# Filler products on TensorE behind three stages and behind each job of the mixed opening

## The chip, the cores and the metric

The kernel runs on one core of one Trainium2 chip. The metric is the device time of one execution in microseconds (us), the median of several runs. TensorE (PE in the profile) runs at one of two clock levels, 2.4 GHz or 1.2 GHz; the profile gives what was granted as a share of the full level, so 1.00 or 0.50 for a stretch at one level.

## What is computed

One decoder layer in float32 for 8 sequences of 512 tokens of width 256, with a context of 1601 tokens of width 128 for each sequence. The reference, cut to its three residual branches:

```python
x = x + latent_attention(layernorm(x))        # 16 heads of 64, keys and values from a latent of 64, causal
x = x + mixed_attention(layernorm(x), ctx)    # 16 heads of 16: causal self attention plus cross attention
x = x + mixture_of_experts(layernorm(x))      # 7 experts and a no-op, two per token, 512 slots per expert

# inside mixed_attention
y = softmax(causal(q @ k.T * scale)) @ v
y = y + softmax(qc @ kc.T * scale) @ vc       # qc from x, kc and vc from the context
return y.reshape(B, T, C) @ Wp + bp
```

## The kernel before

The program runs stage by stage. Each stage is a block with one instruction stream per engine, and the engines meet at its end: `prepare`, `latent_stage`, `latent_attention`, `cross_stage`, `mixed_attention`, `route_stage`, `expert_stage`. Intermediate tensors go through DRAM between stages, so a stage ends when its last stores have landed and the next one starts with loads.

`latent_stage` projects the queries and the latent of each sequence in three products per term (`three_passes`, lines 154 to 158). These are products of 128 rows (the contraction, the partitions of both operands) on 32-bit tiles of type F32R, with up to 512 columns. `latent_attention` runs 64 steps, one for a pair of heads of a sequence. Its last work on TensorE is `values` and `sums` of step 63 (lines 771 and 780). `cross_stage` projects eight sequences; its SyncE stream already issues the loads for step 0 of the next stage into the tiles `d_qs`, `d_ks`, `d_qc` and `d_kc`, before its last sequence. TensorE ends with the value projection (L1130).

`mixed_attention` has 32 steps, one for four heads of a sequence. Heads have width 16. To get float32 precision out of F32R products, the high and low parts are stacked: 48 rows carry the product (16 high, 16 high, 16 low) and a 49th adds the row maximum. Two heads lie on partitions 0 to 63, two on 64 to 127 (`half(a, rows)`), so a product of 48 or 49 rows works on one half of the rows, and two products on different halves can run beside each other.

In each step the maxima for the step after it are made first, by "jobs". A job is one product (`make(number)`) into one of three ring slots of the PSUM tile `pM`; VectorE (`read`) or, for the jobs called "rise", ScalarE (`positive_part`) reads the slot; job n waits until the reader of job n-3 is done. The families are `both` and `self` (causal self scores, 12 jobs), `cross`, `rise` and `leap` (the context's keys in blocks of 512, 48 jobs), `tail` (the last 66 keys, four products each, 4 jobs) and `turn` (a transpose of the maxima, 128 rows). In a step, the jobs lie between the scores (`scores`, L1512, 49 rows) and the values (`values`, L1530, 128 rows and 17 columns, four heads beside each other). For step 0 nothing has made the maxima, so the stage has an opening: 65 jobs one after another, 12 of the self family, one turn, 48 of the cross family in eight rounds of six, and four tails. VectorE sets two more key buffers (memsets, L1397) between the turn and its first cross reduction. The scores of step 0 follow. The PSUM tile `pS` is not used in the opening.

Of the kernel before, what the change touches and what calls it, by code (L numbers as in the profile page):

```python
# [14 lines left out]
P = 128  # L15
B, S, D = 8, 512, 256
DC = D // P
TT = S // P
# [64 lines left out]
def batches(engine, body):  # L83

    body(0)
    with engine.Fori(1, B) as b:
        body(b)


def slotted_steps(engine, count, slots, body):  # L90


    for n in range(slots):
        body(n, n, slots)
    with engine.Fori(1, count // slots - 1) as m:
        for k in range(slots):
            body(m * slots + k, k, slots)
    for k in range(slots):
        body(count - slots + k, k, slots - 1 - k)
# [219 lines left out]
def latent_stage(nc, g, i):  # L319


    with ExitStack() as ctx:
# [12 lines left out]
        pL = r.ps("a_pL", [P, S])  # L335
        pV = r.ps("a_pV", [P, TT, P])
        pQ = r.ps("a_pQ", [P, 4, S])
        x_in, chain_s, xn_ready, tr_done, x_high, x_low = (r.sem(n) for n in (
            "a_x_in", "a_chain", "a_xn_ready", "a_tr_done", "a_x_high", "a_x_low"))
# [4 lines left out]
        JOBS = PAIRS + 1  # L344
# [116 lines left out]
        @block.tensor  # L461
        def _(pe):
            def turn(b):
                at_least(pe, xn_ready, b)
                at_least(pe, x_low, b * DC)
                transpose_tokens(nc, xn, g["ident"], pT).then_inc(tr_done, 1)

            turn(0)

            def batch(b, k, follow):  # L470
                pe.wait_ge(x_low, b * DC + DC)
                at_least(pe, low, b * JOBS - JOBS + 1)
                for d in range(DC):
                    last = three_passes(nc, pL[:, :], (g["ddh"][:, d, :, :], g["ddl"][:, d, :, :]), (xh[k][:, d, :], xl[k][:, d, :]),
                                        d == 0, d == DC - 1)
                last.then_inc(lat_done, 1)
                for q in range(PAIRS):
                    if q == VALUES_AT:
                        pe.wait_ge(whole_ready, b + 1)
                        at_least(pe, v_ready, b)  # L480
                        for t in range(TT):
                            last = nc.tensor.transpose(pV[:, t, :], whole[:, t * P:(t + 1) * P], g["ident"][:, :])
                        last.then_inc(v_done, 1)
                    if q == TURN_AT and follow:
                        turn(b + 1)

                    at_least(pe, low, b * JOBS + q - 2 if q >= 4 else b * JOBS + q - 3)
                    for d in range(DC):
                        cols = slice(q * P, (q + 1) * P)
                        last = three_passes(nc, pQ[:, q % 4, :], (g["wth"][:, d, cols], g["wtl"][:, d, cols]),  # L490
                                            (xh[k][:, d, :], xl[k][:, d, :]), d == 0, d == DC - 1)
                    last.then_inc(q_done, 1)

            slotted_steps(pe, B, K, batch)


def latent_attention(nc, g):
# [4 lines left out]
    with ExitStack() as ctx:  # L502
# [32 lines left out]
        STEPS = B * PAIRS  # L535
# [186 lines left out]
        def _(pe):  # L722
# [52 lines left out]
            def sums(it, k):  # L775
                pe.wait_ge(acc_done, it * ADDS + ADDS)
                at_least(pe, rec_done, PIECES * it)
                for lo, hi, src in ((0, P, prob[k % 2][:, 0, :, 0:P]), (P, S, acc[k % 2][:, :, :])):
                    for h in range(2):
                        last = nc.tensor.matmul(pY[h * LD:(h + 1) * LD, 1, lo:hi], g["ones"][:, 0:LD], src[:, h, :],  # L780
                                                start=True, stop=True)
                last.then_inc(sums_done, 1)
# [27 lines left out]
            for j in range(TT - 2, TT):  # L810
                values(STEPS - 1, K - 1, j)
            sums(STEPS - 1, K - 1)


def stack_parts(sp, dst, parts, it, sem):
# [27 lines left out]
def cross_stage(nc, g, i):  # L843


    with ExitStack() as ctx:
# [226 lines left out]
        @block.tensor  # L1073
        def _(pe):
            pe.wait_ge(interleaved, 2)
            def batch(b):
                for n, job in enumerate(jobs):
                    if n >= 4:
                        freed(pe, b, n - 4)
                    if n == 0:  # L1080
                        at_least(pe, c_in, b * 32 + 32)
                        at_least(pe, low, b * NSPL)
                        at_least(pe, vals, b * NVAL)
                    slot = pJ[:, n % 4, :]
                    if job[0] == "ctx":
                        for q in range(4):
                            t = job[1] * 4 + q
                            if t < CT:
                                rows = P if t < CT - 1 else LAST
                                last = nc.tensor.transpose(slot[:, q * P:q * P + rows], c[0:rows, t, :], g["ident"][0:rows, 0:rows])  # L1090
                        last.then_inc(job_done, 1)
                    if n == OUTPUT_AT:

                        at_least(pe, z_in, b * 16 + 16)
                        at_least(pe, xn_ready, b)
                        for t in range(TT):
                            for q in range(PAIRS):
                                last = nc.tensor.matmul(pO[:, t, :], z[:, q, t * P:(t + 1) * P], g["wvo"][:, q, :],
                                                        start=q == 0, stop=q == PAIRS - 1)
                        last.then_inc(o_done, 1)  # L1100
                    if job[0] == "key":
                        at_least(pe, ctr, b * NCTX + NCTX)
                        lo, wd = NCOL[job[2]]
                        nc.tensor.matmul(slot[:, 0:wd], g["xWck"][:, job[1] * P:(job[1] + 1) * P], cT[:, lo:lo + wd],
                                         start=True, stop=True).then_inc(job_done, 1)
                    if job[0] == "cval":
                        for a in range(2):
                            t = 2 * job[1] + a
                            if t < CT:
                                rows = P if t < CT - 1 else LAST  # L1110
                                last = nc.tensor.matmul(slot[0:rows, a * D:(a + 1) * D], cT[:, t * P:t * P + rows], wcv[:, :],
                                                        start=True, stop=True)
                        last.then_inc(job_done, 1)
                    if n == TURN_AT:
                        at_least(pe, xn_ready, b + 1)
                        at_least(pe, xnT_ready, b * DC)
                        transpose_tokens(nc, xn, g["ident"], pT).then_inc(tr_done, 1)
                    if job == ("split", 0, 0):
                        at_least(pe, xnT_ready, b * DC + DC)
                    if job[0] == "split":  # L1120
                        wt = g[("xWq", "xWk", "xWcq")[job[1]]]
                        for d in range(DC):
                            last = nc.tensor.matmul(slot, wt[:, d, job[2] * P:(job[2] + 1) * P], xnT[:, d, :],
                                                    start=d == 0, stop=d == DC - 1)
                        last.then_inc(job_done, 1)
                    if job[0] == "val":
                        for a in range(2):
                            t = 2 * job[1] + a
                            for d in range(DC):
                                last = nc.tensor.matmul(slot[:, a * D:(a + 1) * D], xnT[:, d, t * P:(t + 1) * P], wv[:, d, :],  # L1130
                                                        start=d == 0, stop=d == DC - 1)
                        last.then_inc(job_done, 1)

            batches(pe, batch)


def mixed_attention(nc, g):
# [5 lines left out]
    with ExitStack() as ctx:  # L1143
# [302 lines left out]
        def _(pe):  # L1446
# [69 lines left out]
            def values(it, c):  # L1516
# [14 lines left out]
                                            prob[0:n, prob_slot(it, c), h, lo:S], start=j == 0, stop=c in (TT - 1, CH - 1))  # L1531
                last.then_inc(pv_done, 1)

            for number in opening:
                make(number)
            for it in range(STEPS):
                for c in range(CH):
                    scores(it, c, 0)
                    for number in before[it, c]:
                        make(number)  # L1540
                    scores(it, c, 1)
                    for number in between[it, c]:
                        make(number)
                    if c > 0:
                        values(it, c - 1)
                    elif it > 0:
                        values(it - 1, CH - 1)
                    for number in after[it, c]:
                        make(number)
# [625 lines left out]
```

## Time and profile before

| | us |
|---|---|
| median of 3 runs | 2922.75 (2917.15 to 2923.72) |
| profiled execution | 2921.84 |
| its span | 2920.1 |
| TensorE busy | 2654.8 (91%) |
| VectorE busy | 2087.4 (71%) |
| ScalarE busy | 1589.7 (54%) |
| mean granted clock of TensorE | 0.954 |

The profile lists, for each stretch of time, how long each engine was busy and the clock that was granted to TensorE. In the lists of instructions a row gives the start, the duration, the engine, the line of the code, the operation, the output and its inputs by name, and the shapes: `48*128 48x512` is a product of 48 rows with 128 weight columns and 512 streamed columns. Products are pipelined, so the record of one is longer than the time until the next can start.

### The profile page before, as it was taken

The numbers are of one execution on the slowest core, as the hardware profiler recorded it, in microseconds if no ns is written. First come the engines' busy times: TensorE is split into PE (matmuls) and PEld (weight loads), VectorE is DVE, ScalarE is ACT, GpSimd is POOL, SyncE is SP. The second block draws the span as 40 slices with busy tenths as digits, with TensorE's granted clock in tenths as the row PEclk, the third lists the DMA queues.
The fourth block names the chain that finished last, engine by engine and source line by source line (L and its number), as shares of the span: only waits on it lengthen the run. The fifth ranks groups of instructions, "written<-read, shape, count | busy, mean of one in ns | idle before, by whom it ended". The sixth has DMA issues, their size and how long they took to land. (4 is left out here: it accounts for less than half of the span.)

```text
span 2920.1 us, 45974 instructions
## 1 busy us (share of the span) xinstructions
PE 2654.8 (91%) x16002; PEld 1512.9 (52%) x16002; DVE 2087.4 (71%) x5551; ACT 1589.7 (54%) x2136; POOL 783.1 (27%) x996
## 2 busy tenths in 40 slices
PE   6879999999689897999999999999999999965598
PEld 5656666665466664444444444444444444354487
DVE  5758888887344537788888888888888888557454
ACT  3424344444122222778878878878878878820232
POOL 1027777778100001111111111111111111115322
PEclk9979999999899997899999999999999999976799
DMA  7865444443568686334424424423433423042253
GB/s 237 314 223 138 134 132 135 136 130 98 201 228 293 233 287 182 75 60 82 80 57 81 81 61 76 87 59 72 87 62 69 87 64 67 5 137 79 62 130 65
DMA packets 217860, 356.57 MB, mean 122 GB/s; under 512 B 53365, under 2 KB 103827, under 8 KB 217528
## 3 DMA queue, kind: packets, MB, share of 16 engines
q1 hardware_dynamic: 199800, 325.58, 41.9%
q0 software_dynamic: 8640, 11.58, 1.9%
q10 hardware_dynamic: 9216, 16.78, 1.5%
q8 instruction: 117, 1.92, 0.3%
q14 instruction: 87, 0.71, 0.1%
HBM read 209.10 MB, written 148.64 MB: 123 GB/s over the span
## 5 line engine op out<-in xcount | busy, mean ns | idle before, releaser
L1433 ACT ACTIVATE d_prob<-d_pS 128x1024 f32<-128x1024 f32 (+4 forms) x1088 | 1004.2, 958 | 275.5 <-PE d_pS L1512 271.2
L1362 DVE TENSOR_REDUCE d_part<-d_pM 128x1 f32<-128x512 f32 x1008 | 655.4, 686 | 64.7 <-PE d_pM L1483 48.5
L1530 PE MATMUL d_pY<-d_prob,d_v 128*17 128x512 f32 (+4 forms) x4352 | 545.0, 573 | 0.7 <-ACT d_prob L1433 0.6
L1483 PE MATMUL d_pM<-d_kc,d_qc 48*128 48x512 f32 x1272 | 514.8, 451 | 11.3 <-DVE d_mean L1390 6.2
L1512 PE MATMUL d_pS<-d_qc,d_kc 49*128 49x512 f32 (+1 forms) x1664 | 486.3, 448 | 14.2 <-ACT d_prob L1433 14.2
L1483 PEld LDWEIGHTS d_pM<-d_kc,d_qc 48*128 48x128 f32 x1272 | 224.2, 189 | 243.9 <-DVE d_part L1362 116.3
L708 ACT ACTIVATE b_prob<-b_pS 128x1024 f32<-128x1024 f32 (+3 forms) x256 | 179.9, 704 | 308.9 <-PE b_pS L761 306.9
L1298 POOL TENSOR_TENSOR d_kd<-d_kc 128x1024 fp32r<-128x1024 f32 x32 | 76.7, 2396 | 846.2 <-DMA d_kc<-c1h 461.2
L675 DVE RECIPROCAL b_rec<-b_pY 128x128 f32<-128x128 f32 x256 | 243.1, 953 | 75.8 <-PE b_pY L780 75.8
L1309 POOL TENSOR_SCALAR_AFFINE_SELECT d_prob<-d_prob 128x256 f32<-128x256 f32 x256 | 104.0, 406 | 707.7 <-ACT d_prob L1433 707.6
L1342 DVE CUSTOM_DVE_ANT_0 d_larger<-d_pM,d_future 128x384 f32<-128x384 f32 (+3 forms) x512 | 228.0, 488 | 78.8 <-PE d_pM L1471 40.7
L1512 PEld LDWEIGHTS d_pS<-d_qc,d_kc 49*128 49x128 f32 (+1 forms) x1664 | 224.5, 182 | 68.3 <-ACT d_prob L1433 57.0
L655 DVE CUSTOM_DVE_ANT_0 b_masked<-b_pM,b_future 128x128 f32<-128x128 f32 (+3 forms) x512 | 223.0, 460 | 28.3 <-PE b_pM L742 21.9
L1367 DVE CUSTOM_DVE_ANT_0 d_larger<-d_pM,d_rise 128x512 f32<-128x512 f32 x264 | 181.3, 687 | 6.5 <-PE d_pM L1483 2.9
L760 PE MATMUL b_pS<-b_q,b_k 128*128 128x512 f32 (+3 forms) x512 | 180.9, 354 | 0.0
L1423 ACT ACTIVATE d_rise<-d_pM 128x512 f32<-128x512 f32 x264 | 158.2, 599 | 32.2 <-PE d_pM L1477 26.5
L771 PE MATMUL b_pY<-b_prob,b_v 128*64 128x512 f32 (+3 forms) x1024 | 166.3, 445 | 1.2 <-POOL b_prob L611 1.2
L1530 PEld LDWEIGHTS d_pY<-d_prob,d_v 128*17 128x17 f32 (+1 forms) x4352 | 88.4, 117 | 152.3 <-issue 130.8
L611 POOL TENSOR_SCALAR_AFFINE_SELECT b_prob<-b_prob 128x256 f32<-128x256 f32 x256 | 104.1, 407 | 234.9 <-ACT b_prob L708 234.8
L761 PE MATMUL b_pS<-b_q,b_k 97*128 97x512 f32 (+3 forms) x512 | 165.8, 325 | 0.0
L760 PEld LDWEIGHTS b_pS<-b_q,b_k 128*128 128x128 f32 x512 | 97.6, 191 | 75.8 <-issue 74.3
L622 POOL TENSOR_TENSOR b_acc<-b_acc,b_prob 128x512 f32<-128x512 f32 (+1 forms) x128 | 128.6, 1005 | 10.6
(259 smaller groups left out, 4414.7 us busy)
## 6 DMA issues: line engine op xcount, KB each, us to landing
b_q<-q0h SPq DMA_DIRECT2D x128, 256.0 KB, 4.0
d_kc<-c1h SPq DMA_DIRECT2D x128, 200.2 KB, 6.8
d_v<-v SPq DMA_DIRECT2D x32, 544.0 KB
q0h<-a_qh SPq DMA_DIRECT2D x16, 1024.0 KB, 4.7
q0l<-a_ql SPq DMA_DIRECT2D x16, 1024.0 KB, 7.4
b_q<-q0l SPq DMA_DIRECT2D x64, 256.0 KB, 4.1
z<-b_z ACTq DMA_DIRECT2D x64, 256.0 KB, 2.0
c_z<-z SPq DMA_DIRECT2D x8, 2048.0 KB, 10.6
```

What stands on the lines that cost most here:

```text
L655: return nc.vector.tensor_tensor_reduce(masked[:, slot, lo:hi], pM[:, slot, lo:hi], future[:, S - w:S], -1.0, FAR, ALU.add, ALU.min, out)
L675: nc.vector.reciprocal(rec[k % 2][:, part], pY[:, 1, part]).then_inc(rec_done, 1)
L708: nc.scalar.activation(prob[k % 2][:, j, :, P * j:S], pS[:, j % 2, :, P * j:S], ACT.Exp, scale=HD ** -0.5).then_inc(exp_done, 1)
L760: nc.tensor.matmul(out, k1[b][:, P * j:P * (j + 1)], q1[k][:, h, P * j:S], start=True, stop=False)
L771: last = nc.tensor.matmul(pY[h * LD:(h + 1) * LD, 0, P * j:S], v[keys(it)][:, j, :], prob[k % 2][:, j, h, P * j:S], start=j == 0, stop=j = ...
L1342: return nc.vector.tensor_tensor_reduce(larger[:, slot, lo:hi], pM[:, slot, lo:hi], future[:, S - w:S], -1.0, FAR, ALU.add, ALU.min, out)
L1362: nc.vector.tensor_reduce(part[k][:, c, n:n + 1], pM[:, slot, :], AX.X, ALU.max, negate=True).then_inc(job_read, 1)
L1367: nc.vector.tensor_tensor_reduce(larger[:, slot, :], pM[:, slot, :], rise[:, x % RISES, :], -1.0, FAR, ALU.add, ALU.min, part[k][:, c, 1:2 ...
L1433: nc.scalar.activation(prob[0:n, prob_slot(it, c), 2 * j:2 * j + 2, lo:S], pS[0:n, j, :, lo:S], ACT.Exp, scale=HW ** -0.5).then_inc(exp_do ...
L1483: nc.tensor.matmul(pM[:, slot, :], qc[k][half(a, PARTS), j, t * P:(t + 1) * P], kc[k][half(a, PARTS), j, n * S:(n + 1) * S], start=True, s ...
L1512: last = nc.tensor.matmul(pS[0:n, j, a, lo:S], keys[k][half(a, PARTS + 1), j, b * P:b * P + n], qry[k][half(a, PARTS + 1), j, lo:S], start ...
L1530: last = nc.tensor.matmul(pY[32 * h:32 * h + HW + 1, lo:S], v[k][0:n, c, :, h], prob[0:n, prob_slot(it, c), h, lo:S], start=j == 0, stop=c ...
```

## The change

Four runs of filler products are added to TensorE's stream. Their results are read by nobody. Each is a product of 128 rows, 128 weight columns and 512 streamed columns of type F32R.

```diff
@@ latent_stage, behind the last batch
             slotted_steps(pe, B, K, batch)
+            pe.wait_ge(low, (B - 1) * JOBS + 1)
+            for _ in range(28):
+                nc.tensor.matmul(pL[:, :], g["wth"][:, 0, 0:P], g["wth"][:, 1, 0:S], start=True, stop=True)
@@ latent_attention, behind the last sums
             sums(STEPS - 1, K - 1)
+            pe.wait_ge(exp_done, STEPS * TT)
+            for _ in range(20):
+                nc.tensor.matmul(pS[:, 0, 0, :], k1[keys(STEPS - 1)][:, 0:P], k1[keys(STEPS - 1)][:, 0:S], start=True, stop=True)
@@ cross_stage, behind the last batch
             batches(pe, batch)
+            pe.wait_ge(xn_ready, B)
+            pe.wait_ge(ones_set, 2)
+            pe.wait_ge(g["d_in_cross"], 16 * 2 * 2 * 3)
+            for _ in range(16):
+                nc.tensor.matmul(pO[:, 0:2, :].rearrange("p t d -> p (t d)"), g["d_kc"][:, 0, 0:P], g["d_kc"][:, 1, 0:S], start=True, stop=True)
@@ mixed_attention, the opening
+            def keep_clock(count):
+
+                for _ in range(count):
+                    nc.tensor.matmul(pS[:, 0, 0, :], kc[0][:, 0, 0:P], kc[0][:, 1, 0:S], start=True, stop=True)
+
+            pe.wait_ge(in_cross[0], 16 * LOADS)
             for number in opening:
                 make(number)
+                keep_clock(1)
```

## Rows read from the trace of the kernel before

**Rows 1.** The page: span, and granted clock in 40 equal slices (9 is 90% or more).

```profile
span 2920.1 us, 45974 instructions
...
PEclk9979999999899997899999999999999999976799
```

**Rows 2.** Table by stretch: length, busy us (instructions) of each engine, clock, DMA share, GB/s.

```profile
170.40:172.60 2.20, 0.00 (x0) 0.00 (x0) 0.69 (x1) 0.60 (x1) 0.00 (x0) 1.00 1.00 389
172.60:186.90 14.30, 0.00 (x0) 0.00 (x0) 5.08 (x8) 0.00 (x0) 0.00 (x0) 0.50 0.80 258
...
176.00:178.00 2.00, 0.00 (x0) 0.00 (x0) 0.00 (x0) 0.00 (x0) 0.00 (x0) 0.50 1.01 392
...
735.80:751.20 15.40, 1.09 (x4) 0.72 (x4) 0.00 (x0) 0.60 (x1) 8.51 (x11) 0.50 0.72 237
...
1126.60:1131.80 5.20, 0.00 (x0) 0.00 (x0) 0.76 (x2) 0.00 (x0) 0.00 (x0) 1.00 0.76 275
...
1143.00:1166.50 23.50, 21.13 (x45) 9.81 (x45) 19.04 (x44) 8.96 (x15) 2.36 (x1) 0.50 0.67 128
...
1168.60:1193.20 24.60, 24.60 (x115) 11.59 (x115) 14.71 (x40) 13.35 (x19) 3.25 (x8) 0.50 0.62 116
...
1231.10:1274.70 43.60, 42.88 (x295) 18.70 (x294) 36.35 (x92) 35.20 (x46) 6.96 (x11) 1.00 0.37 72
```

**Rows 3.** Instructions in order of time: first scores of steps 0 and 2; copies of self sums.

```profile
1168.63 0.77 PE L1512 MATMUL d_pS<-d_qs,d_ks 49*128 49x512 f32 x1
...
1231.18 0.62 ACT L1414 ACTIVATE d_y<-d_pY 128x512 f32<-128x512 f32 x1
...
1262.64 0.50 PE L1512 MATMUL d_pS<-d_qs,d_ks 49*128 49x512 f32 x1
...
1274.70 0.62 ACT L1414 ACTIVATE d_y<-d_pY 128x512 f32<-128x512 f32 x1
```

**Rows 4.** Instructions in order of time: VectorE in the opening, with its wait.

```profile
1154.73 0.69 DVE L1362 TENSOR_REDUCE d_part<-d_pM 128x1 f32<-128x512 f32 x1 [0.28 <-PE d_pM L1483]
```

**Rows 5.** Instructions in order of time: products of 128 rows in the latent stage.

```profile
32.17 0.63 PE L158 MATMUL a_pQ<-a_xh,wth 128*128 128x512 f32 x1
...
33.56 0.39 PE L157 MATMUL a_pQ<-a_xl,wth 128*128 128x512 f32 x1
33.79 0.39 PE L158 MATMUL a_pQ<-a_xh,wth 128*128 128x512 f32 x1
...
42.31 0.48 PE L156 MATMUL a_pQ<-a_xh,wtl 128*128 128x512 f32 x1
```

**Rows 6.** Instructions in order of time: the last stores of two stages, issued on SyncE.

```profile
172.24 0.51 SPq L385 DMA_DIRECT2D q0l<-a_ql  x1
...
1127.48 0.37 SPq L940 DMA_DIRECT2D v<-c_vx  x1
```

**Rows 7.** Instructions in order of time: job, values, job; lower clock, then full clock.

```profile
1178.59 0.73 PE L1483 MATMUL d_pM<-d_kc,d_qc 48*128 48x512 f32 x1
1179.25 1.06 PE L1530 MATMUL d_pY<-d_prob,d_v 128*17 128x256 f32 x8
1180.24 0.79 PE L1483 MATMUL d_pM<-d_kc,d_qc 48*128 48x512 f32 x1
...
1189.94 1.91 PE L1530 MATMUL d_pY<-d_prob,d_v 128*17 128x512 f32 x8
...
1285.44 0.49 PE L1483 MATMUL d_pM<-d_kc,d_qc 48*128 48x512 f32 x1
1285.86 1.07 PE L1530 MATMUL d_pY<-d_prob,d_v 128*17 128x512 f32 x8
1286.86 0.44 PE L1471 MATMUL d_pM<-d_ks,d_qs 48*128 48x384 f32 x1
```

**Rows 8.** Table by stretch, columns as in rows 2: the last step of the mixed stage.

```profile
2526.00:2528.00 2.00, 1.69 (x13) 0.46 (x5) 0.28 (x1) 2.00 (x4) 0.81 (x2) 0.96 0.00 0
2528.00:2530.00 2.00, 1.96 (x10) 0.31 (x10) 0.00 (x0) 1.31 (x2) 0.81 (x2) 0.50 0.02 4
```

## Prediction

> **What bounds the kernel now.** I read the page first, then the table by stage, then the rows of TensorE around each place where the filler goes. TensorE is busy nearly everywhere and its clock is granted in full in most slices; the slice near 1170 us shows 0.7 of it [rows 1]. The table shows where the clock is at its lower level (1.2 GHz of 2.4): behind the latent stage and the start of the latent attention, around the start of the cross stage, and from the start of the mixed stage at 1131.8 us through its whole opening and the first 24.6 us of step 0, where TensorE has no idle time at all [rows 2]. A usual step is set by TensorE too: 43.52 us from one copy of the self sums to the next, at full clock [rows 3], with TensorE busy 42.88 of 43.60 us [rows 2].
>
> In the opening, VectorE leads: it reads the products one after another, and waits up to 0.28 us for a product at two places in each six [rows 4]. From 1143.0 to 1166.5 us TensorE issues 45 products of 48 rows, 0.52 us apiece, and they overlap in pairs, one on each half of the rows [rows 2].
>
> **The change part by part.**
> *Behind the latent stage (28 products).* A product of 128 rows and 512 columns follows another of its kind by 0.23 us at full clock [rows 5], so 28 take 6.4 us from 170.4 to 176.8. The last store of the stage is issued at 172.24 [rows 6] and the DMA engines are at their full share up to 178 [rows 2], so the filler ends under it. TensorE then stands idle for the 10 us to 186.9, and before it needed only 2.3 us of idleness for the clock to fall to the lower level [rows 2]. The attention starts as slowly as now: 0. Were the cover gone, each product would cost its 0.23.
>
> *Behind the latent attention (20).* 4.5 us, from 732.3 to 736.8, under the reciprocals and the last stores. All TensorE work from 735.8 to 751.2 us is 1.09 us of transposes, at the lower clock [rows 2], and the long products start behind it, so 1 us of filler at the front of that stretch leaves the clock low at its end: again 0.
>
> *Behind the cross stage (16).* 3.6 us, from 1126.6 to 1130.2, under the store issued at 1127.48 [rows 6]; mixed work starts at 1131.9. Cost 0, at most 0.3 if TensorE arrives last at the stage's end. The clock now falls after 5.2 us of idleness, at the very start of the mixed stage [rows 2]; with 1.7 us of it the mixed stage starts at full clock. The waits in front of the three fillers are for events long past.
>
> *Behind each job of the opening (65).* This is the costly part. The jobs are products of 48 rows on one half of the rows; a filler uses all 128. The main loop has the same alternation, where the value products (128 rows, L1530) follow a job. At full clock the job of 0.49 us keeps the next full product back for 0.42 us, where its 512 columns take 0.21; and behind the value products the next job starts after 1.00 us. Their stream is 0.85 us of it: at the lower clock those of 512 columns have a record of 1.91 us and those of 256 one of 1.06, so 256 columns are 0.85, and 512 are the same at full clock. At the lower clock a job of 0.73 us keeps the next back for 0.66, that is its record less 0.07, and the way back costs 0.14 (0.99 for 0.85 of stream) [rows 7]. The overlap in pairs is lost as well. A job that stands between two fillers has the full record of 0.49 or 0.79, since its weights cannot be loaded early. So:
> - at full clock: job 0.42, filler 0.21 + 0.13 (I take somewhat less than the 1.00 - 0.85) + 0.09 for its own weights (0.48 against 0.39 in the rows of such a product [rows 5]) = 0.43; together 0.85 us;
> - at the lower clock: job 0.79 - 0.07 = 0.72, filler 0.43 + 0.14 + 0.13 = 0.70 (the 0.13 is my estimate between 0.09 and the 0.16 by which a job's 0.79 exceeds 0.63); together 1.42 us.
> Bounds: 1.13 (no load exposed: 0.43 + 0.13 + 0.43 + 0.14) and 1.50. Either way it is above the 0.52 us that a job takes now, so TensorE becomes the bound of the opening and VectorE's waits vanish into it.
>
> *Which clock.* The stage starts at full clock but works in a thin way: half of the products have 48 rows, and much of the time is spent in changes from one kind to the other. The rows that lie nearest speak against keeping the clock: in the last step it fell at the end of a stretch in which TensorE was busy 1.69 of 2.00 us, when nearly all its products were the scores' 49 rows and the last chunk's 65 [rows 8]; and there are two pauses besides, the 1.7 us at the start and the one in which VectorE sets the key buffers (two memsets) before its first cross reduction. Once low, it stayed low through the 24.6 us of step 0 at no idle time [rows 2]. So I take the lower clock from some 3 us into the stage, and no return in the opening.
>
> *Sum of the opening.* 12 jobs of the self family: 12 x 1.42, less 0.85 for those of 256 and 384 columns, 16.2; the turn 1.1; 48 jobs of 512 columns 68.2; four tails (four products of 66 columns each) 1.5 each, 6.0. That is 91.5 us, less 2.5 for the start at full clock: 89. Now it is 36.8 (from 1131.8, where TensorE's idle stretch ends [rows 2], to the first scores at 1168.63 [rows 3]). So +52 us. The main loop starts low as now: 0. SyncE's loads for step 1, and GpSimd's difference behind them, come earlier than they are needed and wait for nobody. Nothing later hides the delay, since each step is bound by TensorE.
>
> Profiled execution 2921.84 us (span 2920.1) + 52 = 2973.8; the median is 0.9 above it: **2975 us**.
>
> **A rule weighed.** The Trainium skill, "TensorE: Matmul & The Clock Gate", section "Back-to-back issue gap", gives an isolated gap of N/2.4 + 2.5 ns at full clock, 216 ns for 512 columns. By it a filler would cost only that, and the sum would be the stream-only rival's. The 0.42 us between a 48-row product and a 128-row one speaks against it here [rows 7]. "TensorEngine Tiling (Array Packing)", "Key Properties", says that a change of tiling mode drains TensorE, which would set the sum as I have it.
>
> **The rivals.**
> *Clock kept (slower, but little).* If the fillers do hold the full clock throughout, the opening takes 12 x 0.85 - 0.4, 0.8, 48 x 0.85 and 4 x 0.9 = 55 us, +18. Against it, step 0 runs at full clock: from its first scores at 1168.63 to the copy of step 1 at 1231.18 are 62.55 us; a later pair of the same kind takes 12.06 + 43.52 = 55.6 [rows 3]. Gain 7.0, to 9 because step 0 has no values and sums of a step before it; 8. Net +10: 2933. For it: fillers fill what were VectorE's pauses. Against: rows 8.
> *Stream only, clock kept (faster).* If a filler cost only its 0.23 us and hid in the pauses, job and filler would take 0.45, less than the 0.52 now; the opening would save part of its waits of up to 0.28 (two in six jobs, 16 in all, so 0 to 4, take 2) and the main loop 8: 2913. It decides as soon as the pair costs under about 0.67 us at full clock (0.52 + 8/52). Against it stand the changes of kind [rows 7], which are in every step.
> *Low clock, cheap pair.* 1.13 instead of 1.42 a pair: 52 of them and the rest, +36: 2959. It belongs to the forecast's own range.
> *Clock lost late or regained.* Between 2938 and 2955.
>
> **How the numbers follow.** Low clock with exposed loads or cheap pairs (2955 to 2981) 0.66; lost late 0.10; clock kept, pair 0.85 (2930 to 2937) 0.12; stream only 0.08; no effect that can be told 0.04. The range reaches from the clock-kept case to the upper bound, 2931 to 2981, and leaves 0.12 below and little above. A measurement of this kernel can tell some 0.2% (6 us) from no change: faster 0.08, within 0.04, slower 0.88.
>
> **What would show it.** The granted clock of 1132 to 1220 us at its lower level; products of 48 rows and fillers in turn, some 1.4 us a pair; VectorE waiting for TensorE before every reduction; opening near 89 us; the attention and the cross stage unchanged to 0.3 us; steps of 43.5 us. Wrong if a pair takes under 0.6 us, or if the clock stands at 1.00 there.

## The result, and the profile after

The kernel with the fillers takes 2979.03 us in the median (2970.95 to 2984.47, four runs); the kernel before took 2920.95 beside it. The ratio is 1.0185 (95% interval 1.0162 to 1.0208): 1.9% slower. The profiled execution took 2984.47 us, 62.6 more than the profiled one of before. The median lies 2 us below the upper end of the forecast's range, and the profiled execution 3 us above it.

The page of the kernel after, with span and granted clock in 40 equal slices, as in [rows 1]:

```profile
span 2982.6 us, 46234 instructions
...
PEclk8989999999999996599999999999999999985699
```

Two slices, from 1119 to 1268 us, stand at 0.6 and 0.5, where before it was 0.7 and 0.8. The table by stretch says which part it is (columns as in [rows 2]):

```profile
172.00:180.00 8.00, 4.95 (x22) 3.75 (x20) 0.10 (x1) 0.00 (x0) 0.00 (x0) 1.00 0.78 301
180.00:187.60 7.60, 0.00 (x1) 0.00 (x1) 4.98 (x8) 0.00 (x0) 0.00 (x0) 0.50 0.85 217
187.60:200.00 12.40, 10.65 (x26) 6.82 (x27) 8.39 (x37) 0.31 (x1) 0.00 (x0) 0.50 0.70 164
...
1132.50:1136.00 3.50, 3.44 (x13) 2.04 (x13) 2.90 (x19) 0.00 (x0) 3.50 (x2) 0.96 0.03 7
1136.00:1224.00 88.00, 87.84 (x134) 37.08 (x134) 31.20 (x73) 9.55 (x16) 6.55 (x3) 0.50 0.18 34
1224.00:1255.00 31.00, 31.00 (x137) 13.50 (x136) 17.84 (x48) 17.56 (x23) 5.64 (x9) 0.50 0.51 98
1289.10:1332.60 43.50, 42.80 (x295) 18.72 (x294) 36.28 (x92) 35.12 (x45) 6.99 (x11) 1.00 0.37 73
1332.60:1381.40 48.80, 48.27 (x295) 20.89 (x294) 36.49 (x92) 35.27 (x45) 6.90 (x11) 0.86 0.33 67
```

The opening stands at the lower clock for 88 us, with TensorE busy in 87.84 of them and VectorE in 31.2. The latent attention starts at the lower clock as before, though 28 fillers ran ahead of it. A step of the main loop takes 43.5 us as before [rows 3], but the next one 48.8: the clock fell inside it.

The instructions in order of time show the pair, first at full clock, then at the lower one, with VectorE between, and the end of the opening:

```profile
1132.56 0.41 PE L1476 MATMUL d_pM<-d_ks,d_qs 48*128 48x128 f32 x2 [1.70 <-PEq L852]
...
1133.69 0.50 PE L1548 MATMUL d_pS<-d_kc 128*128 128x512 f32 x1
1134.11 0.50 PE L1476 MATMUL d_pM<-d_ks,d_qs 48*128 48x256 f32 x2
1134.54 0.50 PE L1548 MATMUL d_pS<-d_kc 128*128 128x512 f32 x1
...
1142.69 0.79 PE L1482 MATMUL d_pM<-d_ks,d_qs 48*128 48x512 f32 x1
...
1143.41 0.79 PE L1548 MATMUL d_pS<-d_kc 128*128 128x512 f32 x1
1143.52 0.69 DVE L1353 CUSTOM_DVE_ANT_0 d_larger<-d_pM,d_future 128x512 f32<-128x512 f32 x1 [0.75 <-PE d_pM L1482]
...
1144.14 0.79 PE L1482 MATMUL d_pM<-d_ks,d_qs 48*128 48x512 f32 x1
...
1147.26 0.37 PE L1504 MATMUL d_pM<-ident,d_negm 128*16 128x128 f32 x1 [0.16 <-DVE d_negm L1353]
...
1147.99 0.79 PE L1494 MATMUL d_pM<-d_kc,d_qc 48*128 48x512 f32 x1
...
1217.43 1.06 PE L1499 MATMUL d_pM<-d_kc,d_qc 48*128 48x66 f32 x4
...
1224.28 0.79 PE L1523 MATMUL d_pS<-d_qs,d_ks 49*128 49x512 f32 x2
...
1289.14 0.62 ACT L1425 ACTIVATE d_y<-d_pY 128x512 f32<-128x512 f32 x1
```

The kernel before had its first mixed product at 1131.88:

```profile
1131.88 1.19 PE L1465 MATMUL d_pM<-d_ks,d_qs 48*128 48x128 f32 x6 [5.28 <-PEq L846]
```

At full clock, 1133.69 to 1134.54 is a pair: 0.85 us, with a job of two products of 256 columns each. At the lower clock, 1142.69 to 1144.14 is one: 1.45, a job of 0.72 and a filler of 0.73. VectorE's reduction at 1143.52 has waited 0.75 us for TensorE, and it now waits for nearly every product of the opening. From the first product at 1132.56 to the first scores at 1224.28 the opening takes 91.7 us, where it took 36.75: +55.0.

The rest of the 62.6: +0.7 us up to the first mixed product (1132.56 against 1131.88); +2.3 from the first scores to the self sums of step 1 (64.86 us against 62.55): the clock came back 31 us into the main loop and not 24.6; about 6.4 from two later falls of the clock, in steps of 48.8 and 44.7 us; -1.0 in the last step, where now it was before that had a fall [rows 8]; about -0.8 is left for the rest.

### The profile page after: what moved, and what is told of

The parts are those of the page before. It is cut to its first block and busy times, and to the rows that moved or that the text cites. A ratio compares the mean times of both kernels' runs of the same rounds, so it can differ in the third digit from the quotient of the medians.

```text
span 2982.6 us, 46234 instructions
## 1 busy us (share of the span) xinstructions
PE 2740.9 (92%) x16131; PEld 1553.8 (52%) x16131; DVE 2090.4 (70%) x5551; ACT 1590.5 (53%) x2136; POOL 785.4 (26%) x996
```

## Experiments

All times stand beside runs of the kernel before on the same chip (medians 2921.6 to 2923.0). "Opening" is the time from the first mixed product to the first scores; "to the copy" that from the first scores to the copy of the self sums of step 1. Before: 36.75 and 62.55 us. A kernel without a ratio was executed once; its differences are read inside its trace. Where a row does not say otherwise, the three pieces at the stage ends are kept.

| kernel | opening | to the copy | profiled, us | ratio (95%) |
|---|---|---|---|---|
| the full change | 91.7 | 64.9 | 2984.5 | 1.0185 (1.0162 to 1.0208) |
| stage ends alone | 36.75 | 62.6 | 2922.1 | 1.0006 (0.9994 to 1.0018) |
| opening alone | 93.9 | 62.3 | 2979.8 | |
| fillers of half height | 39.6 | 62.4 | 2924.5 | |
| fillers of 128 columns | 71.9 | 65.3 | 2960.4 | |
| two behind each job | 70.5 | 54.2 | 2947.7 | |
| by twos behind pairs | 42.5 | 54.2 | 2917.3 | 1.0020 (0.9997 to 1.0044) |
| the same, 384 columns | 51.7 | 56.0 | 2932.1 | 1.0028 (1.0010 to 1.0047) |
| the same, no cross filler | 44.3 | 55.8 | 2923.2 | |
| by twos, longer pieces | 45.1 | 54.2 | 2928.0 | 1.0000 (0.9988 to 1.0011) |
| one piece of 16 at the end | 43.9 | 54.2 | 2922.3 | 0.9996 (0.9986 to 1.0006) |
| that, and stage fronts | 43.6 | 54.2 | 2917.1 | 0.9987 (0.9976 to 0.9997) |

### Which part of the change costs

The theory was that of the prediction: the opening carries it all, the stage ends nothing. First the stage ends alone:

```diff
-            pe.wait_ge(in_cross[0], 16 * LOADS)
             for number in opening:
                 make(number)
-                keep_clock(1)
```

> The fillers behind the latent stage, the latent attention and the cross stage alone; none in the opening. Theory (they lie under stores and cost nothing): latent attention starts as slowly as before, the mixed stage starts at full clock and falls to the lower level within some 4 us, since VectorE sets its pace; the opening stays near 36.8 us and the time at 2921 us, within 3. Rival A (they delay the ends of their stages by their own length, 6.4 + 4.5 + 3.6 us): 2936. Rival B (a mixed stage that starts at full clock keeps it): the opening is no longer, and step 0 gains its 7 to 8 us: 2913.

Measured: 2924.88 us in the median of ten runs beside 2922.51, ratio 1.0006: no difference that can be told. The mixed stage begins at full clock and is at the lower one from 1135.4 us, 3.3 us in; its opening is 36.75 us long to the hundredth: 3.3 us at full clock bring nothing where VectorE sets the pace. Rivals A (+14.5) and B (-8) are out. Then the opening alone, without the three pieces at the stage ends:

> The 65 fillers of the opening alone; none at the ends of the three stages. Theory (the opening carries the whole cost, and the cross filler only gives it its first 3 to 4 us at full clock): the opening is at the lower clock from its start, 1.44 us a pair, 93 to 95 us instead of 91.7; the time is 2977 to 2988, that of the full change. Rival (a tenth or more of the 62 us comes from the stage ends): 2975 or less.

Measured: 2979.8 us, opening 93.9. It is at the lower clock from its first product, behind 5.4 us in which TensorE stood idle; behind the 1.7 us of the full change the stage started at full clock:

```profile
1132.61 0.66 PE L1465 MATMUL d_pM<-d_ks,d_qs 48*128 48x128 f32 x2 [5.42 <-PEq L846]
1133.20 0.79 PE L1537 MATMUL d_pS<-d_kc 128*128 128x512 f32 x1
```

So the whole cost is the opening's, and all that the filler behind the cross stage bought is 2.2 us of it (91.7 against 93.9).

### What in a filler costs

Rows or columns? The filler was given the job's own half of the rows, 48 of them:

```diff
-                keep_clock(1)
+                keep_clock(jobs[number][0][-1])       # the half a
...
-                nc.tensor.matmul(pS[:, 0, 0, :], kc[0][:, 0, 0:P], kc[0][:, 1, 0:S], ...)
+                nc.tensor.matmul(pS[:, 0, a, :], kc[0][half(a, PARTS), 0, 0:P], kc[0][half(a, PARTS), 1, 0:S], ...)
```

> Each filler of the opening uses the 48 rows of the same half of TensorE as the job ahead of it, not 128 rows; columns, number and place stay. Theory (the cost is the use of all rows: a full-height product can't run beside a job, and each change of kind holds up the next product): filler and following job run side by side on the two halves, so a pair takes 0.43 us at the lower clock, VectorE sets the pace again with 0.52, the opening is 37 to 41 us, and the time 2920 to 2928. Rival A (every added product costs its stream of 0.43): the pair takes 0.86, the opening 56 us, the time 2941 to 2945. Rival B (the added instruction costs the same whatever its rows): 2979.

Measured: opening 39.6 us, 2924.5 us in all. The list in order of time, at the lower clock:

```profile
1149.87 0.79 PE L1494 MATMUL d_pM<-d_kc,d_qc 48*128 48x512 f32 x1
...
1150.46 0.62 PE L1547 MATMUL d_pS<-d_kc 48*128 48x512 f32 x1
...
1150.73 0.79 PE L1488 MATMUL d_pM<-d_kd,d_qc 48*128 48x512 f32 x1
1150.89 0.62 PE L1494 MATMUL d_pM<-d_kc,d_qc 48*128 48x512 f32 x1
```

A filler starts 0.27 us ahead of a job and runs beside it; the next job follows 0.16 us later. 65 added products of 512 columns cost 2.8 us where they leave the other half free, and 57 where they take it (the opening alone, at the lower clock throughout). Both rivals are out: neither the stream of an added product nor its being there is what costs. Then the rows were kept and the columns cut to 128:

> The 65 fillers of the opening keep their 128 rows but have 128 columns, not 512. Theory (a pair is 0.43 + 0.43 us of stream and 0.58 us of changes of kind and loads): the filler's stream falls from 0.43 to 0.11 at the lower clock, the pair from 1.44 to 1.12, the opening from 91.7 to some 71, the time from 2982 to 2960, within 4. Rival A (the cost is the stream alone): 0.52 a pair at most, VectorE's pace, 2921 to 2925. Rival B (a fixed time per change that hides the short stream): above 2970.

Measured: opening 71.9 us, 2960.4 in all.

```profile
1150.28 0.79 PE L1494 MATMUL d_pM<-d_kc,d_qc 48*128 48x512 f32 x1
1151.00 0.47 PE L1548 MATMUL d_pS<-d_kc 128*128 128x128 f32 x1
1151.40 0.79 PE L1488 MATMUL d_pM<-d_kd,d_qc 48*128 48x512 f32 x1
1152.13 0.47 PE L1548 MATMUL d_pS<-d_kc 128*128 128x128 f32 x1
1152.53 0.79 PE L1494 MATMUL d_pM<-d_kc,d_qc 48*128 48x512 f32 x1
```

The pair takes 1.125 us (1150.28 to 1152.53 is two), against 1.445: 0.32 less, which is 384 columns at 1.2 GHz. What is left beside the two streams (0.43 and 0.11) is 0.59 us in each pair, the same as with 512 columns (1.445 - 0.86). That is the price of two changes of kind together with the weight loads they expose; how it divides between the two isn't shown. It was the same at both widths, so a narrower filler only saves its own stream.

### When the clock stays

In the prediction a rival kept the full clock with one filler to a job. In the runs the clock was lost. If too little full-height work was the reason, more of it should keep the clock, and twice the fillers be cheaper than one each:

```diff
-                keep_clock(1)
+                keep_clock(2)
```

> Two fillers behind each job of the opening instead of one; nothing else differs from the full change. Theory (at full clock a job and its filler take 0.85 us and the clock is lost because too little of that is full-height work): with two, the clock stays at its full level; the group takes 0.85 + 0.22 = 1.07 us, the opening 67 to 71 us, and step 0 gains 7: 2945 to 2950, so twice the fillers cost less than one each. Rival A (the clock falls as with one): 1.44 + 0.43 = 1.87 us a group, opening some 119 us, time 3010.

Measured: 2947.7 us, 37 less than the profiled execution with single fillers. The opening is at full clock in all of its 70.5 us:

```profile
1131.01 0.41 PE L1476 MATMUL d_pM<-d_ks,d_qs 48*128 48x128 f32 x2 [1.70 <-PEq L852]
```

```profile
1131.00:1201.50 70.50, 70.26 (x213) 32.83 (x213) 34.30 (x92) 9.56 (x16) 10.03 (x4) 1.00 0.23 43
```

A group takes 1.08 us, and step 0, which now starts at full clock, reaches its copy after 54.2 us, 8.4 less than before. TensorE was as busy with one filler (87.84 of 88.00 us) as with two (70.26 of 70.50), and only with two was the clock full. Being busy isn't enough. Nor was the pause ahead of the stage the reason: it was 1.70 us with one filler and with two.

The prize of 8.4 us is thus real. Can it be had for less than the opening's loss? Two ways were tried: fillers by twos behind each pair of jobs, so that the pairs still overlap, and one piece of 16 behind the whole opening, ahead of the first scores.

```diff
-            for number in opening:
+            for n, number in enumerate(opening):
                 make(number)
-                keep_clock(1)
+                if n % 2 == (1 if n < place[("turn", 0), 0] else 0):
+                    keep_clock(8 if number == first["cross", 0] + 3 else 2)
```

> The fillers of the opening come by twos, behind each pair of jobs (one job on either half), not singly behind each job; eight instead of two stand where VectorE sets the key buffers. The stage ends are as in the full change. Theory (the single filler costs two changes of kind and the overlap of the pair, and leaves TensorE too thin for the full clock; twos keep the pairs and halve the changes): at full clock a pair of jobs and two fillers take some 0.43 + 0.43 + 0.22 us, about the 1.04 us that VectorE needs for its two reductions, so the opening stays at full clock and is 37 to 43 us long; step 0 gains the 7 us of its slow start: 2914 to 2922. Rival A (the clock falls all the same): 0.43 + 0.86 + 0.28 = 1.6 us instead of 1.04, opening some 54 us, time 2939. Rival B (as dear per filler as the single ones): above 2960.

Measured: in the profiled execution the theory holds in the clock, the opening and the total: full clock throughout, opening 42.5 us, 54.2 us to the copy, 2917.3 us in all. A group took 1.18 us (two in 2.35, 1149.02 to 1151.37) where 1.08 was expected:

```profile
1149.02 0.50 PE L1494 MATMUL d_pM<-d_kc,d_qc 48*128 48x512 f32 x1
1149.15 0.50 PE L1488 MATMUL d_pM<-d_kd,d_qc 48*128 48x512 f32 x1
1149.58 0.74 PE L1548 MATMUL d_pS<-d_kc 128*128 128x512 f32 x2
...
1151.37 0.50 PE L1494 MATMUL d_pM<-d_kc,d_qc 48*128 48x512 f32 x1
```

But the ten runs go from 2917 to 2950 us, with a mean clock from 0.966 down to 0.951, and their median is 2924.6: no gain, and above the 2914 to 2922 that were expected. The best execution was the profiled one. Still, these 72 fillers are about as many as the 65 of the full change, and the profiled execution is 67 us shorter: how they are grouped counts for more than their number.

```diff
             for number in opening:
                 make(number)
-                keep_clock(1)
+            pe.wait_ge(in_cross[0], 16 * LOADS)
+            keep_clock(16)
```

> No fillers among the jobs; 16 of them in one piece behind the whole opening, ahead of the first scores. The stage ends are as in the full change. Theory (long full-height products with no gap bring the clock back; so it did on the earlier stages): 16 fillers take 16 x 0.43 = 6.9 us at the lower clock, less what is at full clock at their end, 5 to 7; step 0 then runs at full clock and gains 7: net -2 to 0, 2919 to 2922. Rival A (the clock doesn't come back, or is lost again in step 0): +6 to +7, 2928. Rival B (step 0 is not slower for its clock): the same 2928.

Measured: 2921.8 us in the median beside 2921.6. The end of the opening and the piece of 16 run at the lower clock (16 products in 6.72 us), and the scores behind them at full clock:

```profile
1167.93 2.65 PE L1499 MATMUL d_pM<-d_kc,d_qc 48*128 48x66 f32 x16
1170.51 6.72 PE L1548 MATMUL d_pS<-d_kc 128*128 128x512 f32 x16
1177.17 0.50 PE L1523 MATMUL d_pS<-d_qs,d_ks 49*128 49x512 f32 x2
```

The piece costs 7.1 us of opening and gives 8.4 back. It does what it was expected to do, steadily (2917.5 to 2924.7 in ten runs), and the net of -1.2 is too little to tell from nothing in the medians.

To mend the fillers by twos, they were made narrower, and the long piece was moved ahead of the wait that it had been put behind:

```diff
-                    nc.tensor.matmul(pS[:, 0, 0, :], kc[0][:, 0, 0:P], kc[0][:, 1, 0:S], start=True, stop=True)
+                    nc.tensor.matmul(pS[:, 0, 0, 0:3 * P], kc[0][:, 0, 0:P], kc[0][:, 1, 0:3 * P], start=True, stop=True)
...
-                    keep_clock(8 if number == first["cross", 0] + 3 else 2)
+                    keep_clock(7 if number == first["cross", 0] + 1 else 2)
```

> Fillers by twos behind each pair of jobs, as in the run before, but with 384 columns instead of 512, and the longer piece (seven) stands one pair earlier, where VectorE sets the key buffers and TensorE waits for it. Theory (in that run the eight fillers came behind the wait and held VectorE up for 2.5 us, and a group took 1.20 us where VectorE needs 1.04): a group takes 1.20 - 2 x 0.05 = 1.10 us, the opening 38 to 40 us, all at full clock; step 0 keeps its gain of 8.4 us: the profiled execution 2911 to 2915, the median 2913 to 2920, since single executions lose the clock somewhere. Rival (thinner fillers no longer hold the clock in the opening): 2925 to 2940.

Measured: a miss. 2933.7 us in the median of twelve runs, ratio 1.0028: slower. The table by stretch:

```profile
1131.70:1145.30 13.60, 12.30 (x50) 7.12 (x50) 11.43 (x43) 1.79 (x3) 7.64 (x3) 1.00 0.09 26
1145.30:1189.70 44.40, 44.40 (x129) 22.00 (x130) 24.44 (x56) 11.21 (x17) 4.01 (x5) 0.50 0.35 64
```

The clock was full until just behind the pause for VectorE's memsets and then gone for the rest of the opening, where a group takes 1.66 us at the lower clock. The estimate of the group, 1.10 us at full clock, was near (the next run has 21 of them in 24.4 us at full clock, 1.16 each); that it would hold the clock was wrong.

> The same kernel without the 16 fillers behind the cross stage. Theory (the fillers among the jobs can hold the full clock but not bring it back, so the one behind the cross stage decides for the whole opening): the opening is at the lower clock throughout, a group takes 0.43 + 0.64 + 0.28 = 1.35 us, the opening 46 to 50 us, step 0 starts slowly as before, and the time is 2930 to 2935. Rival (they bring it back by themselves): within 4 us of the kernel with the cross filler.

Measured: a miss too, on the other side: 2923.2 us, opening 44.3. The time is below the 2930 to 2935 of the theory and 8.9 below the profiled execution with the cross filler, so the rival missed as well in its number, though not in its mechanism.

```profile
1130.00:1145.90 15.90, 15.31 (x44) 8.88 (x44) 10.93 (x41) 1.13 (x2) 7.66 (x3) 0.50 0.07 18
1145.90:1173.20 27.30, 27.30 (x108) 15.03 (x106) 20.36 (x49) 8.44 (x15) 2.38 (x1) 1.00 0.53 101
```

The stage began at the lower clock and got the full one back at 1145.9, just behind the piece of seven (1141.97 to 1144.5). So my reason for the whole opening's clock (it depends on what stood ahead of the stage) fell: a long piece inside it brings the clock back. It was lost once more at 1173.2, at the tails, whose products have 66 columns. In the next one, fillers of 512 columns again, the places at the turn, at the pause and at the tails were strengthened:

```diff
...
+                if n == turn - 1:
+                    keep_clock(4)
+                elif n == turn + 2:
+                    keep_clock(8)
+                elif n % 2 == (1 if n < turn else 0):
+                    keep_clock(2 if n < len(opening) - 6 else 3)
```

> Fillers of 512 columns by twos behind each pair of the opening, as in the first run with twos, with three things added where the runs so far lost the clock: four instead of two ahead of the turn, eight at the pause of VectorE's memsets but one pair earlier, three instead of two at the last three places, where the jobs are short. Theory (the narrower twos lost the clock at the pause and at the tails in the two profiles; full-width ones with these pieces hold it everywhere): opening all at full clock, 40 to 42 us, step 0 at 54.2 us to its copy: profiled execution 2915 to 2918, median 2915 to 2920, and the executions no more spread than before's. Rival (twos are too thin for the full clock in some executions wherever the pieces stand): again single executions of 2930 to 2950 and a median of 2923 or more.

Measured: 2922.0 us in the median, ratio 1.0000 (0.9988 to 1.0011), runs from 2919.9 to 2933.7. In the profiled execution the clock fell 2.3 us into the stage and came back at 1144.7, in the course of the long pieces. It also lost the clock in two steps of the main loop (48.8 and 44.7 us, the same two lengths as in the full change), which is 6.5 of its 2928.0 us:

```profile
1134.50:1144.70 10.20, 10.20 (x25) 4.95 (x24) 6.76 (x25) 0.00 (x1) 5.41 (x2) 0.50 0.00 1
1144.70:1177.30 32.60, 32.60 (x123) 17.07 (x123) 23.16 (x53) 9.57 (x16) 2.38 (x1) 1.00 0.49 93
```

The strengthened places held in this execution, and the fall was at a place where the profile of the first run with twos had none. Neither the theory nor the rival is settled by it: the spread is less than with the first twos, the median no better than before. Why one execution holds the clock there and another doesn't stays open.

### Where a filler does bring something

The fillers at the stage ends ran far ahead of the work that they were to serve. In the last kernel the piece of 16 is kept, and fillers stand at the front of the two stages that start slowly:

```diff
@@ latent_attention, ahead of the first job
+            for _ in range(9):
+                nc.tensor.matmul(pY[:, 0, 0:256], g["wp"][:, 0, 0:P], g["wp"][:, 1, :], start=True, stop=True)
@@ cross_stage, ahead of the batches, and in batch 0 ahead of the wait for z
+            def front(count):
+
+                for _ in range(count):
+                    nc.tensor.matmul(pO[:, 0, :], g["xWq"][:, 0, 0:P], g["xWq"][:, 1, :], start=True, stop=True)
+
+            front(5)
...
+                        if isinstance(b, int) and b == 0:
+                            front(5)
```

> The kernel with one piece of 16 fillers behind the opening, and fillers also at the front of the two stages that start slowly, where TensorE waits for loads: nine fp32 products of 256 columns ahead of the latent attention's first product, five at the front of the cross stage and five behind its first transposes. Theory (the fillers at the stage ends were wasted on the two, since TensorE stood idle for 11 us behind them; nearer to the first product they count): the latent attention's first 13 us and the output products of the cross stage (7.1 us at 751) run at full clock and take some 2 to 4 us less together, and the piece behind the opening nets -1: 2915 to 2919. Rival A (the fillers delay the first products or the clock is lost again at once): 2921 or more. Rival B (the latent attention's start is set by VectorE, so its clock is worth nothing): only the cross stage's 2 us, 2918 to 2920.

Measured: 2918.7 us in the median of twelve runs beside 2921.8, ratio 0.9987 (0.9976 to 0.9997): faster than before by 0.13%, the one version that is. The interval only just leaves out 1, and this is the best of six versions with repeated runs, so the size of the gain is uncertain. The profiled execution took 2917.1 us. First the front of the cross stage:

```profile
739.77 2.40 PE L1086 MATMUL c_pO<-xWq 128*128 128x256 f32 x10 [1.58 <-PEq L505]
745.17 1.09 PE L1104 MATMUL c_pJ<-ident,c_ctx 128*128 128x128 f32 x4 [3.01 <-DMA c_ctx<-in_ctx]
746.05 3.44 PE L1086 MATMUL c_pO<-xWq 128*128 128x256 f32 x10
```

Five fp32 products have ten records. The output products behind them then run at full clock; before, they stood at 0.64 for their first 7.1 us:

```profile
751.00:760.00 9.00, 9.00 (x43) 7.93 (x42) 0.00 (x0) 0.00 (x0) 0.00 (x0) 1.00 0.03 10
```

```profile
751.20:758.30 7.10, 7.09 (x21) 5.88 (x22) 0.00 (x0) 0.00 (x0) 0.00 (x0) 0.64 0.03 10
```

(The first is the kernel with the fronts, the second the kernel before.) From the first transposes of the cross stage to the first mixed product it is 383.7 us, before 386.9, and 385.8 to 388.2 in the eleven other kernels: 2 to 4.5 us gained. The opening and step 0 together give 1.5 more (+6.9 - 8.4). The latent attention gave next to nothing: from its first product to its first values 15.28 us against 15.52. There the clock was full for 3 us of it and fell again at 188.5, and TensorE waited up to 0.79 us at a time for VectorE. What that start would take with the full clock held isn't shown by this, so rival B is left open. The fronts were not run without the piece of 16; what each part brings is read from the stages of the one trace.

## Why the prediction was right, and where it was off

- **The place.** That the three stage ends cost and bring nothing in the time (stage ends alone: 1.0006) and that the opening bears it all is shown.
- **The pair.** 0.85 us at full clock and 1.42 at the lower one were predicted; 0.85 and 1.45 were measured. The job's 0.72 came out, the filler was 0.73 for 0.70. That most of the price is the change between half height and full height, and not the stream, is shown by the fillers of half height and of 128 columns. The Trainium skill, "TensorEngine Tiling (Array Packing)", "Key Properties", names the change of tiling mode as what drains TensorE; the 0.59 us that stay in a pair with 512 columns and with 128 agree with it, though exposed weight loads are in them too.
- **The sum of the opening.** 89 was predicted, 91.7 came. The self jobs took 14.7 for 13.7 (with the wait for VectorE's last reduction ahead of the turn), the turn 0.7 for 1.1, the 48 cross jobs 69.4 for 68.2, the four tails 6.9 for 6.0.
- **The clock.** The lower level from 3 us into the stage, and no return in the opening: both came, the fall at 1135.7. Two fillers behind each job show that the rival with the clock kept was no idle one, and that its gain in step 0 was sized well (8 against 8.4). Of the two grounds given for the low clock, thin work and pauses, they bear out the first: the pause ahead of the stage was there with two fillers too. Why the clock fell is shown no further than that.
- **The step that failed** is "the main loop starts low as now: 0". It starts low, but not as now: the clock came back 31.0 us after the first scores and not 24.6, which cost 2.3 us. And I took the main loop's own clock for granted. It fell in the profiled execution from 1333.7 to 1347.3 and from 1425.8 to 1429.3, some 6.4 us together. Other profiles show such falls too: at 1750 us with the narrow fillers, at 1798 with the piece of 16, at 2494 with the stage ends alone. So they need no fillers among the jobs. The one profile of the kernel before has none ahead of its last step; its executions do run longer with a lower mean clock (2919.6 us at 0.953, 2933.0 at 0.947), but where they lose it no trace shows. Of the 11 us by which the profiled execution missed the forecast, the opening has 2.8, the start of the main loop 2.3 and the two falls 6.4. The medians differ by 58.1 us where 52.3 were forecast; the first two terms are 5.1 of the 5.8 between. That the median missed the forecast by only 4 is in part luck: the kernel before had 2920.95 beside it, 1.8 less than the median that the forecast started from.
- **The slow starts.** That the pieces behind the latent stage and the latent attention change nothing was right. I had booked the cross stage's slow start at 0 and asked no more of it; the kernel with the fronts shows that it held 2 to 4.5 us.

## What to carry to other kernels

A filler is cheap only where it is of the same kind as its neighbours or comes in one piece: price each change between half-height and full-height products, here 0.3 us at the lower clock with the loads it exposes, before asking what the clock may give. Put it where TensorE waits directly ahead of the work that it is to serve, not at the end of the stage before, and first look whether TensorE leads in that work at all. And take the verdict from many runs: one profile of the fillers by twos showed a gain of 4 us that the median didn't have.

## What the runs showed of the hardware

- TensorE can be busy without a gap and be held at the lower clock: 87.84 of 88.00 us with jobs of 48 rows and single fillers, 0.50. The Trainium skill, "TensorE: Matmul & The Clock Gate", "Why this matters for your kernels", wants idle gaps avoided so that the clock stays; here there were none, and the clock was low all the same, while two fillers to a job kept it full at the same busy share. The measurement decides.
- The clock came back behind one piece of 16 products of 512 columns, and behind seven of 384 columns that followed fillers by twos. It can be lost in the middle of steady steps with TensorE busy in 48.27 of 48.80 us, as the step from 1332.6 of the full change shows.
- An added product of 48 rows and 512 columns on the half that is free costs nearly nothing where VectorE sets the pace: 65 of them 2.8 us.
